# Graph attention layer on eight cores: base sum on GpSimd, weights ahead of the last sums, third chunk scored by VectorE

## The diff under test

GpSimd, after its last merge, scales the merged sums once more and adds the mean of x; ScalarE writes that mean after mask 56. On VectorE the base sum goes, the weights of all 64 steps are made in the main loop ahead of all sums, and the sums of units 2, 3 and 4 move ahead of some work of earlier units. TensorE transposes units 0 and 1 after the fifth tile's products and projects them after the sixth's. ScalarE's order in the tail follows. The third chunk's three pieces of x are scored by VectorE alone, as the first two chunks' are.

```diff
-PRODUCTS = 4
+PRODUCTS = 7
 SCORE_AFTER = {piece[3] + (k >= PRODUCTS): [k] for k, piece in enumerate(X_PIECES) if piece[0] > 0}
-BASE_AFTER = 57
+X_MEAN_READY_AFTER = 56
-SPREAD_AFTER = {4: 1, 13: 2, 25: 3, 37: 4, 49: 5}
+SPREAD_AFTER = {4: 1, 12: 2, 25: 3, 37: 4, 49: 5}
 # GpSimd
             add(1)
             add(2)
-            multiply(4)
-            add(3)
-            multiply(5)
-            multiply(6)
             pool.wait_ge(s_arg, 3)
             scale_old(1)
+            add(3)
             add(4)
+            merge(1)
             add(5)
-            merge(1)
 ...
             scale_old(4)
             merge(4)
+            scale_old(NC - 1)
+            pool.wait_ge(s_old, NC - 1)
+            pool.wait_ge(s_xt, 1)
+            nc.gpsimd.tensor_tensor(merged, merged, x_mean[:, :].unsqueeze(1).to_broadcast([P, T, E]), ALU.add)\
+                .then_inc(s_base, 1)
 # ScalarE, main loop
+                if i == X_MEAN_READY_AFTER:
+                    act.wait_ge(s_xm, 1)
+                    act.wait_ge(s_const, 2)
+                    nc.scalar.activation(x_mean[:, 0:D], x_mean_ps, ACT.Copy, scale=TINY).then_inc(s_xt, 1)
 # ScalarE, tail
             exp_h(1)
+            copy_transposed(2)
+            copy_transposed(3)
             inverse_deviation(0)
             inverse_deviation(1)
-            copy_transposed(2)
+            exp_h(2)
+            copy_transposed(4)
             normalise_unit(0)
-            exp_h(2)
-            copy_transposed(3)
+            inverse_deviation(2)
+            exp_h(3)
             normalise_unit(1)
-            exp_h(3)
-            inverse_deviation(2)
-            copy_transposed(4)
             inverse_deviation(3)
 # VectorE
-            for i in range(NB - 5):
+            for i in range(NB):
 ...
-                if i == BASE_AFTER:
-                    dve.wait_ge(s_xm, 1)
-                    dve.wait_ge(s_const, 2)
-                    nc.vector.tensor_scalar(x_mean[:, 0:D], x_mean_ps, TINY, None, ALU.mult).then_inc(s_xt, 1)
-                    dve.wait_ge(s_xt, 1)
-                    dve.wait_ge(s_merge, NC - 2)
-                    nc.vector.scalar_tensor_tensor(out=merged, in0=merged, scalar=f[:, NC - 1:NC],
-                                                   in1=x_mean[:, :].unsqueeze(1).to_broadcast([P, T, E]),
-                                                   op0=ALU.mult, op1=ALU.add).then_inc(s_base, 1)
-                    dve.wait_ge(s_base, 1)
 ...
             sums(0)      # waits for s_base
             sums(1)
-            for i in range(NB - 5, NB):
-                late_weights(i)
+            sums(2)
             scale_h(0)
             positive(0)
             scale_h(1)
             positive(1)
+            sums(3)
             residual(0)
 ...
             shift_unit(1)
-            sums(2)
             scale_h(2)
             positive(2)
-            sums(3)
+            sums(4)
             residual(2)
             statistics(2)
             variance(2)
             scale_h(3)
-            sums(4)
             positive(3)
 # TensorE
-                if i == NB - 6:
-                    transposes(0)
-                    transposes(1)
 ...
             products_of(first, 0, 8)
+            transposes(0)
+            transposes(1)
+            products_of(second, 0, 8).then_inc(s_acc, 1)
             project(0)
             project(1)
-            products_of(second, 0, 8).then_inc(s_acc, 1)
             products_of(third, 0, 6)
             transposes(2)
```

More of the change, by code:

```diff
@@ L605, in _ @@
                     exponents(ARGS_AFTER[i])
-                if i == BASE_AFTER:
-                    dve.wait_ge(s_xm, 1)
-                    dve.wait_ge(s_const, 2)
-                    nc.vector.tensor_scalar(x_mean[:, 0:D], x_mean_ps, TINY, None, ALU.mult).then_inc(s_xt, 1)
-                    dve.wait_ge(s_xt, 1)
-                    dve.wait_ge(s_merge, NC - 2)
-                    nc.vector.scalar_tensor_tensor(out=merged, in0=merged, scalar=f[:, NC - 1:NC],
-                                                   in1=x_mean[:, :].unsqueeze(1).to_broadcast([P, T, E]),
-                                                   op0=ALU.mult, op1=ALU.add).then_inc(s_base, 1)
-                    dve.wait_ge(s_base, 1)
-            def late_weights(i):
-                dve.wait_ge(s_mask, i + 1)
-                pair_weights(i).then_inc(s_wts, 1)
             def sums(n):
@@ L623, in sums @@
                 dve.wait_ge(s_acc, n + 1)
+                if n == 0:
+                    dve.wait_ge(s_base, 1)
                 at, bank, k = place(NC - 1, lo)
```

## The computation

```python
def _L0_gnn_ref(h, adj, W, a):              # h = x: 8192 x 128, adj: 8192 x 8192 int32
    Wh = h @ W
    a1, a2 = (a[:Fout], a[Fout:])
    s_key = Wh @ a1
    s_qry = Wh @ a2
    e = leaky_relu(s_qry[:, None] + s_key[None, :], negative_slope=0.2)
    scores = jnp.where(adj > 0, e, -1e9)
    attention = softmax(scores, axis=1)
    return elu(attention @ Wh)

x = layernorm(x + _L0_gnn_ref(x, adj, W, a))
```

## Where the time went without the edit

| what | value |
|---|---|
| time, median of 3 runs | 148.02 us (147.81 to 148.05) |
| profiled execution: its own time | 147.65 us |
| profiled execution: span, slowest core | 145.8 us |
| spans of the eight cores | 145.0 to 145.8 us |
| PE busy | 132.5 us (91%) |
| DVE busy | 118.5 us (81%) |
| ACT busy | 106.5 us (73%) |
| POOL busy | 53.1 us (36%) |
| GpSimd scaling of the merged sums (L324), one | 1.9 us |
| GpSimd addition to the merged sums (L331), one | 2.4 us |
| VectorE's mean of x (L609), one | 0.28 us |

### One profiled run, no edit

One profiled execution on the slowest core, in us unless ns is written; L12 is line 12 of the kernel. 1 busy time (PEld: TensorE's weight loads), 2 busy tenths in 40 slices (PEclk: granted clock), 3 DMA queues, 4 the chain that ended last, 5 costly groups with the idle time before them and its releaser, 6 DMA issues.

```text
span 145.8 us, 3206 instructions; the slowest of 8 cores (145.0 to 145.8 us)
## 1 busy us (share of the span) xinstructions
PE 132.5 (91%) x1104; PEld 128.1 (88%) x1104; DVE 118.5 (81%) x257; ACT 106.5 (73%) x238; POOL 53.1 (36%) x46
## 2 busy tenths in 40 slices
PE   7787999999999999999999999999999989698630
PEld 7657999999999999999998999999989989497620
DVE  0579999879998689997889998797996999856582
ACT  3249697986998669889669899569999978022562
POOL 2000005833388712386723297903189400000000
PEclk9999999999999999999999999999999999959998
DMA  3999999999999999999999999999999970000112
GB/s 91 253 321 319 339 322 323 318 363 324 339 337 301 284 322 323 354 286 333 331 343 344 340 336 293 288 323 361 335 310 319 371 271 31 0 0 0 38 40 72
DMA packets 12545, 38.62 MB, mean 265 GB/s; under 512 B 1392, under 2 KB 2288, under 8 KB 12528
## 3 DMA queue, kind: packets, MB, share of 16 engines
q1 hardware_dynamic: 12384, 38.15, 80.5%
q10 hardware_dynamic: 144, 0.26, 0.5%
HBM read 37.88 MB, written 0.52 MB: 263 GB/s over the span
## 4 chain that ended last, share of the span: by engine, by line
PE 39%; DMA 26%; DVE 15%; ACT 11%; issue 7%; SPq 0%; ACTq 0%; DVEq 0%
PE acc_b L746 24%; DMA adj<-adjT 23%; PE acc_a L746 10%; DVE wts L555 5%; ACT mask L396 5%; ACT z_all L413 3%; DMA wa_t<-WTa 3%; PE acc_a L815 2%; PE r_ps L771 1%; DVE dot L523 1%; DVE stats L664 1%; DVE wts L547 1%; DVE z_all L612 1%; DVE z_all L626 1%; ACT ln_var L467 1%
## 5 line engine op out<-in xcount | busy, mean ns | idle before, releaser
L396 ACT ACTIVATE mask<-adj 128x512 bf16<-128x512 int32 (+1 forms) x114 | 70.8, 665 | 16.0 <-DMA adj<-adjT 15.4
L547 DVE SCALAR_TENSOR_TENSOR wts<-r_ps,u,mask 128x512 f32<-128x512 f32 x104 | 71.9, 744 | 9.8 <-ACT mask L396 9.4
L746 PE MATMUL acc_b<-z_all,wts 128*128 128x129 f32 x608 | 72.3, 278 | 2.7 <-DVE wts L555 1.8
L746 PEld LDWEIGHTS acc_b<-z_all,wts 128*128 128x128 f32 x608 | 70.2, 194 | 4.1 <-issue 3.7
L746 PE MATMUL acc_a<-z_all,wts 128*128 128x129 f32 x416 | 48.1, 276 | 0.5 <-DVE wts L555 0.3
L746 PEld LDWEIGHTS acc_a<-z_all,wts 128*128 128x128 f32 x416 | 47.1, 192 | 1.1 <-issue 0.4
L413 ACT ACTIVATE z_all<-x_all,z_all 128x128 f32<-128x128 f32 x64 | 24.3, 388 | 0.0
L305 POOL TENSOR_TENSOR x_acc<-x_acc,x_all 128x512 f32<-128x512 f32 x14 | 17.9, 1276 | 16.1 <-DVE b_arg L541 15.3
L314 POOL TENSOR_TENSOR dot<-x_all,k_key 128x512 f32<-128x512 f32 x12 | 15.3, 1272 | 16.3 <-DVE sk L517 16.3
L555 DVE SCALAR_TENSOR_TENSOR wts<-r_ps,u,mask 128x512 f32<-128x512 f32 x24 | 16.5, 744 | 1.8 <-ACT mask L396 1.3
L331 POOL TENSOR_TENSOR z_all<-z_all,chunk_sums 128x1032 f32<-128x1032 f32 x4 | 9.5, 2385 | 3.4 <-ACT chunk_sums L445 3.4
(11 more groups left out here) (71 smaller groups left out, 61.3 us busy)
## 6 DMA issues: line engine op xcount, KB each, us to landing
adj<-adjT SPq DMA_DIRECT2D x64, 512.0 KB, 17.7
x_all<-x SPq DMA_DIRECT2D x15, 256.0 KB, 17.6
out<-x_all SPq DMA_DIRECT2D x3, 128.0 KB, 2.2
x_all<-x ACTq DMA_DIRECT2D x1, 256.0 KB, 4.3
out<-x_all SPq DMA_DIRECT2D x2, 64.0 KB, 1.8
wa_t<-WTa SPq DMA_DIRECT2D x1, 65.0 KB, 4.1
w_in<-W SPq DMA_DIRECT2D x1, 64.0 KB, 17.0
```

The costliest lines, as they stand in the source:

```text
L396: return nc.scalar.activation(mask[:, i % MASK_SLOTS, lo:hi], adj[:, i % ADJ_SLOTS, lo:hi], ACT.Relu, scale=OPEN)
L547: return nc.vector.scalar_tensor_tensor(out=wts[:, i % W_SLOTS, lo:hi], in0=r[:, lo:hi], scalar=u[:, i:i + 1], in1=mask[:, i % MASK_SLOTS, ...
L746: return nc.tensor.matmul(acc(c, t), lhs, z_all[:, j, :], start=j == START[c] and place(c, t)[2] == 0, stop=j == END[c] - 1, skip_group_ch ...
```

## Measured

Faster: a run takes 1.6% less time than it did.

The changed kernel takes 145.63 us (median of 4 runs, 145.53 to 146.09) against 148.04 us (147.81 to 148.43) beside it. The ratio is 0.9841, with a 95% interval of 0.9812 to 0.9870. Timed a second time on another chip it took 145.4 us against 147.67 us there, a ratio of 0.9846 (0.9802 to 0.9890). The slowest core's span fell from 145.8 to 143.7 us.

The account below looks back on a forecast made before the run. TensorE was taken to bound the kernel to about 119 us, VectorE from there. Tail 3.9 minus 1.3 minus 0.2, so about 2.2 to 2.4 us, less 0.3 for scoring and waits: 148.0 minus 2.0 gives 146.0 us, range 145.1 to 147.5.

Parts of the forecast that it names:

- VectorE sets the pace from 119 us on, and the last weights come 2.4 us earlier: Last ten half-block weights: with base, mean and sums gone from ahead, they end near 124.9 us instead of 127.24.
- GpSimd's slower base sum costs nothing, as its first reader comes much later: Before the tail: GpSimd's scaling and addition, 1.9 and 2.4 us, end near 119 us, long before the reader at 125.
- TensorE stays busier and its clock doesn't fall between 125 and 135 us: Near the end: TensorE, at 0.76 of 2.4 GHz from 125 to 130 us before, should now stay busier there.
- The tail: Behind the last weights: 3.9 us gained, minus 1.3 for work behind the last sums and 0.2 for ScalarE's order.
- 0.3 us off for the third chunk's scoring and new waits: Ahead of the tail: scoring costs VectorE 0.8 us, mostly in idle time; 0.3 us deducted for it and new waits.
- The other side, 148.5 us: TensorE runs dry in the first chunks, and blocking sums and statistics eat the tail's gain: 148.5 us; chance of slower 0.07.

## Afterwards

### Why the prediction was right, and which of its steps were mis-sized

The forecast was 146.0 us, 2.0 us below the kernel before; measured were 145.63 us, 2.4 us below it, a ratio of 0.9841 (0.9812 to 0.9870). The main cause of the gain is VectorE's time ahead of the last weights: the base sum, the mean of x and two sums, some 2.3 us net, were taken from ahead of them, and the last weights end 18.31 instead of 20.65 us after step 52 begins. With the base sum and the mean alone put back there, the last weights end 1.28 us later and the end comes 1.27 us later, on all eight cores.

**VectorE sets the pace from 119 us on, and the last weights come 2.4 us earlier.** Right. From the first weights of step 52, the first of the last twelve blocks, they come 2.34 us earlier; ScalarE's mean of x took 0.26 us of it back, where 0.2 had been put. As was forecast, the masks don't hold them back, but the margin has shrunk: the last mask is ready 0.4 to 1.1 us before it is used, where it was 2.5 to 3.6 us. In one execution with the third chunk scored by GpSimd it was used up on two cores, and the end came 0.1 and 0.5 us later there.

**GpSimd's slower base sum costs nothing, as its first reader comes much later.** Right: it ends at 120.13 us and is read at 125.60. The forecast had its end near 119, with the reader at 125. It costs nothing only because the order was changed with it. With the base sum moved alone, VectorE came to the first sum at 119.9 on the slowest core, waited 0.95 us for it, and the kernel took 149.38 us beside 149.67 (ratio 0.9966, interval 0.9938 to 0.9994). The Trainium skill, "GPSIMD Engine Reference", section 3.1, puts an addition of two tensors at about 2.6 cycles per element on GpSimd and 1 on VectorE; for 1,032 elements at the page's 1.2 GHz that is an estimate of 2.24 us on GpSimd. This case's trace agrees: 2.21 us for the addition of the mean and 2.38 for a merge. With its scaling GpSimd spends 4.1 us on what VectorE did in 1.29 us in one pass, and the kernel is still faster.

**TensorE stays busier and its clock doesn't fall between 125 and 135 us.** Right: from 125 to 130 us TensorE is busy for 4.37 to 5.00 us, where it was for 3.73, and the granted clock is 1.00 on all eight cores up to 135, where three of eight had fallen before. With the base sum moved alone, which leaves the gaps between the last weights as they were, two of eight fell; in the six profiled executions with all weights ahead of all sums none of 48 did before 135 us.

**The tail: the last unit's sum 3.9 us earlier, less 1.3 us for the third unit's statistics put behind it and 0.2 us for ScalarE's new order.** The mechanism was right. The 1.5 us given back behind the last sum were 1.53 us measured: from that sum to the end it takes 5.97 us instead of 4.44. The 3.9 us were mis-sized in two ways that partly hide each other. They were read as the difference of a measured start on core 3 and a reckoned one; measured on that core, from step 52 on, the last sum comes 4.43 us earlier. But core 3 had run part of its tail at 1.2 GHz. On the cores that kept 2.4 GHz the last sum comes 3.59 us earlier, and the end 2.06. At equal clock the change is worth 2.06 us in the tail; on a core whose clock had fallen, 2.9 us. That the forecast's 2.2 to 2.4 us lie between the two is partly luck. In the execution before, the slowest core was one whose clock had fallen: it ended its last normalisation at 143.85 us, and the latest core at full clock at 143.24. So up to 0.6 us of the difference of the two profiled executions are the clock's. No run held the work and changed only the clock, so its share of the timed 2.4 us stays open.

**0.3 us off for the third chunk's scoring and new waits.** Neither shown nor refuted. In the first pair of executions the median core reached step 52 0.6 us later after the change (107.14 us against 106.52), so something was lost ahead of the tail, and whether to the change or to scatter stays open. Between the changed kernel and the one with the scoring given back to GpSimd, on one chip, there was almost no such difference (106.57 and 106.51 us), and they took 145.4 and 145.09 us, with overlapping ratios (0.9846 and 0.9822, half-widths of 0.004). So the scoring gives no part of the gain. It was to be absorbed by VectorE's idle time of some 0.5 us per block. That idle time was read too large: from 26 to 38 us VectorE idled for 2.0 us on the core that was read, some 0.3 us per block. The cost itself was put right at 0.8 us: by the page the products take VectorE 2.8 us more and the row sums 2.0 us less. The 0.4 us between the forecast and the measured 145.63 us lie inside the interval of the ratio (145.3 to 146.1 us for a kernel before of 148.04), and no term can be blamed for them.

**The other side, 148.5 us.** It needed TensorE to run dry in the first chunks and the blocking sums to eat the tail's gain. The first came in part: from 26 to 38 us TensorE idled for 1.54 us on one core of the changed kernel's first execution, for 0.07 to 0.55 us on the others and for 0 to 0.68 us before; on a second chip it was under 0.3 us. The core with 1.54 us began step 52 no later than the median. The second didn't come: VectorE's waits at the third and fourth unit's sums, 2.12 and 0.57 us, are less than the time won ahead of them, as the third unit's sum starts 4.86 us earlier and the end comes 2.06 us earlier.

What the new tail order is worth by itself was put too high: with it undone, and all else of the change kept, the third unit's sum came 3.5 us later, but the end only 0.67 us later, where 1.6 us had been expected. An earlier sum is not an earlier end when the work in between is only moved behind it. Within the tail the parts add up so: weights first with the base on GpSimd gives 1.39 us, the new order 0.67 us more; or, taken the other way, order and weights first without GpSimd give 0.79 us, and GpSimd's base 1.27 us more, which alone gives at most 0.6 us. Weights first with nothing else changed was not run.

### What to carry to other kernels

Work can go to an engine that takes three times as long for it, if the order of the program moves its first reader far enough behind: here 4.1 us on GpSimd for 1.29 on VectorE. The move without the new order gave 0.3 to 0.5 us of 2.4. Measure a stage from an event just ahead of it on every core, not from the start of the span, and compare cores of the same granted clock: the tail's size, read on a core that had run part of it at half clock, was off by 0.85 us. Count what an order puts behind the milestone that it brings forward. When one engine is relieved, look at how far ahead the next supplier runs: the masks' lead over the weights is now 0.4 to 1.1 us, so moving the weights forward again can gain no more than that until the masks come earlier too.

### What the runs showed of the hardware

- TensorE's clock fell on three of eight cores in the same stretch of the same execution, though all eight had the same gaps there (TensorE busy for 4.84 us from 120 to 125 and for 3.73 or 3.74 us from 125 to 130 on each). Such a core needed 0.8 to 0.9 us more from step 52 to its end (37.26 to 37.33 us against 36.40 to 36.43).
- From step 52 on, nearly all cores at full clock repeat each other within 0.03 us, across chips too (34.34 to 34.40 us on all cores of the changed kernel on two chips; with GpSimd's scoring two cores took 34.43 and 34.81), while they reach step 52 up to 1.2 us apart in one execution (106.19 to 107.37 us). The scatter of the kernel's time comes from ahead of it, where the adjacency's loads keep the DMA engines 92 to 104% busy from 20 us on.
- The weights' passes on VectorE didn't slow down beside GpSimd's: they take 744 ns each in the kernel before and after, with GpSimd now busy for 3.9 to 4.8 of the 5 us from 115 to 120, where it had been idle (at most 0.11 us).
